# One ScalarE operation issued earlier among the bank copies of a gated attention stage

**Trace summary.** One profiled execution on the slowest core, in us unless ns is written; L12 is line 12 of the kernel. 1 busy time (PEld: TensorE's weight loads), 2 busy tenths in 40 slices (PEclk: granted clock), 3 DMA queues, 4 the chain that ended last, 5 costly groups with the idle time before them and its releaser, 6 DMA issues.

```text
span 1064.4 us, 16468 instructions
## 1 busy us (share of the span) xinstructions
PE 922.0 (87%) x6039; PEld 534.1 (50%) x6039; DVE 767.8 (72%) x1837; ACT 410.6 (39%) x678; POOL 349.0 (33%) x446
## 2 busy tenths in 40 slices
PE   7899999899999988788999994799999668988666
PEld 3434444443444466563444441455667447766345
DVE  5578888767666466778576669757666897788875
ACT  2345556554323343343433357132222334322233
POOL 6272323222313353332332330322121344333332
PEclk9899999999999977779999998799999898988768
DMA  5363122211000000000000000000000000000000
GB/s 133 86 181 94 47 68 59 71 31 74 0 1 1 1 1 2 1 2 1 1 1 1 1 0 1 3 1 1 1 1 1 1 1 1 2 1 2 0 11 30
DMA packets 11532, 24.34 MB, mean 23 GB/s; under 512 B 1323, under 2 KB 7635, under 8 KB 11315
## 3 DMA queue, kind: packets, MB, share of 16 engines
q1 hardware_dynamic: 11152, 22.30, 7.2%
q10 hardware_dynamic: 294, 0.91, 0.3%
HBM read 15.69 MB, written 7.34 MB: 22 GB/s over the span
## 4 chain that ended last, share of the span: by engine, by line
PE 60%; DVE 29%; issue 4%; POOL 4%; ACT 2%; DMA 0%; DVEq 0%; POOLq 0%; ACTq 0%
PE ps L1058 5%; PE ps L1065 4%; PE ps L1053 4%; PE ps L412 4%; PE ps L362 3%; PE ps L2700 2%; DVE a_MN L542 2%; PE ps L2106 2%; PE ps L382 2%; PE ps L2103 2%; DVE XN L159 2%; PE ps L1352 2%; DVE g_C L1862 2%; PE ps L938 2%; PE ps L1077 1%
## 5 line engine op out<-in xcount | busy, mean ns | idle before, releaser
L542 DVE TENSOR_REDUCE a_MN<-ps 128x1 f32<-128x384 f32 (+3 forms) x154 | 93.2, 637 | 24.9 <-PE ps L365 23.3
L1281 POOL TENSOR_TENSOR f_Y<-f_Y,f_TT 128x512 f32<-128x512 f32 x48 | 61.0, 1271 | 131.6 <-DVE f_TT L1137 131.6
L1229 ACT ACTIVATE f_HH<-ps,pack_zero 128x512 f32<-128x512 f32 x64 | 44.1, 688 | 94.6 <-PE ps L1053 94.5
L666 ACT ACTIVATE a_PT<-ps 128x1024 f32<-128x1024 f32 x56 | 57.4, 1026 | 58.3 <-PE ps L382 58.1
L112 POOL TENSOR_TENSOR rs<-t,mhalf 128x4 f32<-128x4 f32 x36 | 37.2, 1032 | 128.3 <-DVE t L95 126.9
L1058 PE MATMUL ps<-f_XS,pack_zero 128*128 128x512 f32 x128 | 73.0, 652 | 0.0
L1137 DVE SCALAR_TENSOR_TENSOR f_TT<-ps,pack_zero,f_X 128x512 f32<-128x512 f32 x64 | 47.8, 747 | 33.8 <-PE ps L1065 33.4
L1065 PE MATMUL ps<-f_HH,pack_zero 128*128 128x512 f32 x128 | 66.3, 600 | 5.0 <-DVE f_TT L1137 5.0
L1053 PE MATMUL ps<-f_XS,pack_zero 128*128 128x512 f32 x128 | 67.4, 608 | 0.7 <-DVE f_XS L1021 0.7
L2445 PE MATMUL ps<-pack_one,XNT 128*128 128x352 f32 x128 | 52.8, 561 | 12.8 <-ACT XNT L182 7.0
L362 PE MATMUL ps<-a_KS,a_QS 72*128 72x128 bf16 (+3 forms) x224 | 53.9, 303 | 8.5 <-DVE a_MN L542 7.6
(11 more groups left out here) (334 smaller groups left out, 2185.6 us busy)
## 6 DMA issues: line engine op xcount, KB each, us to landing
scratch<-a_parts SPq DMA_DIRECT2D x16, 384.0 KB, 3.3
a_QS<-scratch SPq DMA_DIRECT2D x14, 288.0 KB
a_KS<-scratch SPq DMA_DIRECT2D x42, 96.0 KB
pack_one<-in_one SPq DMA_DIRECT2D x1, 2694.5 KB, 9.4
pack_zero<-in_zero SPq DMA_DIRECT2D x3, 884.5 KB, 4.5
X<-in_x SPq DMA_DIRECT2D x4, 256.0 KB, 10.1
out_x<-X SPq DMA_DIRECT2D x4, 256.0 KB, 2.1
a_QS<-a_MT SPq DMA_DIRECT2D x42, 4.0 KB
```

Of the source, the lines that this page charges most:

```text
L542: dve.tensor_reduce(M.a_MN[:, n % 2, ti, h0:h0 + k], bank(M, M.bank["a_max", n, jj], 128 * (ti + 1) * k).rearrange("p (a c) -> p a c", a=k ...
L666: act.activation(M.a_PT[:, c % 8, 0:1024], M.ps[:, a * 512:a * 512 + 1024], ACT.Exp).then_inc(made.sem, made.tick(n, hh))
L1281: pool.tensor_tensor(M.f_Y[:, i, :], M.f_Y[:, i, :], M.f_TT[:, u % 3, :], ALU.add).then_inc(made.sem, made.tick(n, u))
```

**Starting point.**

- median of 3 runs: 1070.32 us (1066.29 to 1070.92)
- time of the profiled execution: 1066.29 us
- span of the profiled execution: 1064.4 us
- mean granted TensorE clock: 0.914
- busy PE / DVE / ACT / POOL: 922.0 / 767.8 / 410.6 / 349.0 us
- chain that ended last: PE / DVE / POOL / ACT: 60% / 29% / 4% / 2% of the span
- ScalarE head copies `pack_zero<-ps` L2262, step `q_e<-q_e` L1688: about 0.60 us each, 0.71 us each

**Computes.**

```python
def _L1_attn_a_ref(x, Wq, Wk, Wv, Wa, ba, Wo, gamma, beta):
    ...
    def step(S, inp):
        q_t, k_t, v_t, a_t = inp
        S = a_t[..., None] * S + k_t[..., None] * v_t[..., None, :]
        o_t = jnp.einsum('bhji,bhj->bhi', S, q_t)
        return (S, o_t)
    ...
    out = jnp.moveaxis(outs, 0, 1).reshape(Bx, Tx, D_INNER) @ Wo
    return out + residual

def fp4_quant_dequant(x):
    shape = x.shape
    xb = x.reshape(shape[:-1] + (shape[-1] // BLOCK, BLOCK))
    scale = jnp.max(jnp.abs(xb), axis=-1, keepdims=True) / 6.0
    scale = jnp.maximum(scale, jnp.float32(1e-12))
    xn = xb / scale
    idx = jnp.searchsorted(_MID, jnp.abs(xn))
    q = _GRID[idx] * jnp.sign(xn) * scale
    return q.reshape(shape)
```

**Patch.** In ScalarE's program of the tiled gated stage, `quant_steps` for b - 1 is issued ahead of the four head copies of b, and no longer behind the second of them. The instructions, their operands and their semaphores are the same, and the other engines' programs are untouched.

```diff
--- before.py
+++ after.py
@@ -2270,10 +2270,10 @@
             key_squares(act, S, M, b + 1)
             query_factors(act, S, M, b + 1)
             norms_copy(act, S, M, b + 1)
+        if b:
+            quant_steps(act, S, M, 5, b - 1)
         for j in range(4):
             heads(b, j)
-            if b and j == 1:
-                quant_steps(act, S, M, 5, b - 1)
             if more and j:
                 turned(b + 1, j - 1)
         if b:
```

**After the run.** New time over old: 1.008, so slower.

| | before | after |
|---|---|---|
| median of 5 runs each | 1070.17 us (1066.29 to 1070.92) | 1077.23 us (1075.22 to 1077.60) |
| ratio | 1 | 1.008 (95% interval 1.0059 to 1.0100) |
| time of the profiled execution | 1066.29 us | 1078.66 us |
| mean granted TensorE clock of that execution | 0.914 | 0.904 |

What follows compares the result with a forecast made beforehand. The prediction took TensorE to set the pace in the tiled gated stage. Its terms, 0 + 0 + 4.6 + 1.7 = +6.3 us, took 1070.3 us to 1076.6 us, range 1072.0 to 1079.5.

Steps and rivals of the forecast that it cites:

- Step 1: ScalarE's quantizer step for b = 1 and 2: its input is there, it moves into idle time, gain zero.
- Step 2: b = 3: head copies stand behind the step, so TensorE's heads(3, 2) starts near 814.7, a stall of 4.6 us.
- Step 3: TensorE behind the b = 3 stall: granted clock falls as after idling over 844:848, adding 1.7 us.
- strongest way to the other side: TensorE keeps full clock through the b = 3 stall: only 4.6 us lost, 1074.9 us; chance of within 0.5%: 0.35.

**Why the prediction was right on the outcome and missed on the clock's size.**

The prediction said slower by 0.6%, to 1076.6 us; measured were 1077.23 us, and a ratio of 1.008. "The stretch" is the way on TensorE from the start of heads(3, 0) to the next stage's first product, and "the step" is ScalarE's one activation for the quantizer, on q_e. Point by point:

**The main cause.** The loss comes from b = 3 alone, where ScalarE waits for the quantizer's input while a finished head bank waits for its copy, and TensorE cannot start heads(3, 2). With the step early for b = 3 only, the stretch from heads(3, 0) to the next stage's first product took 26.68 us, as in the changed kernel (26.67), and the kernel was slower by a ratio of 1.011 (1.0072 to 1.0148). With the step early for b = 1 and 2 only it took 15.42 us, as in the kernel before, and the ratio was 1.0004 (0.9972 to 1.0035).

**Step 1, that the moves for b = 1 and 2 are free, was right.** q_e is ready before TensorE has finished the first heads. In the changed kernel ScalarE still waited 1.58 us for TensorE between the early step and the first copy, for b = 1 and for b = 2. There was no gain either, since VectorE reads the step's result behind mask products that wait for TensorE: for b = 1 it read it 6.64 us behind the start of heads(1, 0), before and after. From heads(1, 0) to heads(3, 0) TensorE took 65.61 us before and 65.60 us after.

**Step 2, the stall of 4.6 us, was right.** The rows of the kernel before show why b = 3 differs; they are TensorE's output product of b = 1 and the start of heads(2, 0), the output product of b = 2, and VectorE's last operation on the step's input for b = 3:

```profile
757.03 3.73 PE L2117 MATMUL ps<-pack_one,pack_zero 128*128 128x128 f32 x32
...
779.36 1.09 PE L2106 MATMUL ps<-h_PP,h_V 128*64 128x128 f32 x16
...
796.11 3.73 PE L2117 MATMUL ps<-pack_one,pack_zero 128*128 128x128 f32 x32
...
812.90 0.43 DVE L1683 TENSOR_SCALAR q_e<-q_v 128x512 int32<-128x512 int32 x1 [1.17 <-POOL q_v L1712]
```

Without a further batch element TensorE has no keys and queries to compute ahead of the heads, so heads(3, 0) began 9.79 us behind the output product of b = 2 (796.11 to 805.90), where heads(2, 0) began 22.33 us behind that of b = 1. The step's input came sooner too, but not by as much: VectorE's last operation on it began 16.8 us behind the output product, against 20.8 us (757.03 to 777.80). So it began 1.6 us ahead of heads(2, 0), and 7.0 us behind the start of heads(3, 0).

The change did not move that input: the step for b = 3 began 7.47 us behind heads(3, 0), before (805.90 to 813.37) and after (807.99 to 815.46), and all that changed is who stands behind it. The first head copy began 0.63 us after the step, and TensorE started heads(3, 2) 4.56 us later than before, counted from heads(3, 0).

**Step 3, that the stall would also cost clock, was right in kind and wrong in size.** I had put the work lost to a low clock behind the stall at 1.7 us, from another place in the trace, where 4 us of idleness were followed by 3 to 4 us at a low clock. It was 6.7 us: 4.52 us in heads 2 and 3 and 2.17 us in the output product. The granted clock stood at 0.50, the level of 1.2 GHz, for 16 us after TensorE resumed. With the stall filled by 20 useless products the clock stayed at 1.00 and the stretch was 19.97 us, so the 4.55 us of wait and the 6.70 us of clock part cleanly. The wrong term was the length of the slow spell, which I had copied from a place where other products followed. What ran in it changed its length. With 12 useless 128x128 products put between the stall and heads(3, 2), the clock was back about 6 us after TensorE resumed, and the stretch became shorter (25.44 us) with more work in it. That rests on one profiled execution.

On this the Trainium skill, "TensorE: Matmul & The Clock Gate", section "What's actually happening", says that the slow clock is the default state and that activity releases it. The trace agrees as far as this: idleness took the clock from 1.00 to 0.50, and products of one kind brought it back sooner than those of another. The Trainium skill, "TensorE: Matmul & The Clock Gate", section "Terms", puts the penalty of a throttled time at about that time multiplied by one minus the clock ratio. For 16 us at one half that is an estimate of 8 us. The rows show 6.7 us, and they decide. For 0.79 us of that time TensorE waited for ScalarE's copy, as it did at the full clock; where the rest of the difference lies was not sought.

**The prediction's strongest way to the other side, that TensorE keeps its full clock through the stall, did not occur,** but the filled stall shows its price: the stretch 4.55 us longer than before, and a ratio of 1.003 (0.9997 to 1.0063). The ratio lies within half a per cent, its interval does not quite.

**What stays open.** The stretch lost 11.25 us, where the prediction had 4.6 + 1.7 = 6.3 us, and the ratio of 1.008 says 8.6 us (6.3 to 10.7). That the predicted total lies so near the measured one is luck: the term for the clock was about four times too small, and the total came out below the stretch's loss. With the step early for b = 3 only the total was 7.7 to 15.8 us more, which does hold 11.25. Whether something behind the stretch gives 2 to 3 us back is not shown. In its first 65 us nothing does in the profiled executions: the eighth of GpSimd's operations on q_HQ began 65.3 us behind the stretch before the change and 65.6 us after it. The whole way behind the stretch took 243.1 us before and 242.1 us after in the profiled executions, but 248.3 us with the step early for b = 1 and 2 only, where the program from there on is the same, so chance alone makes 5 us there. The totals scatter likewise, and with the clock: 31 runs of the kernel before took from 1062.54 us at a mean granted clock of 0.921 to 1076.42 us at 0.902.

**What to carry to other kernels.**

An engine that runs in order gives everything behind an instruction the wait of that instruction. Before moving one forward, read for each turn of the loop when its input is finished, above all in the last turn, where work that used to fill the time ahead of it is missing. Here it was TensorE's work on the next keys and queries. Two of 3 turns had room, and the third lost 11.25 us of its stretch for an activation of 0.7 us. When a stall of TensorE is forecast, price the clock apart from the wait, from a place where products of the same kind follow, because what followed changed how long the low clock lasted here (16 us or about 6 us). If neither an early nor a late place is free, a place one instruction later may be nearly so: behind the first copy the same step cost 1.40 us.

**What the runs showed of the hardware that was not expected.**

- The head products (lines 2103 and 2106, float32, those of line 2106 with 64 columns of weights) ran at a granted clock of 1.00 for over 10 us where the clock was high when they began (805.90 to 816.44, before the change). Where it was at 0.50 when they began, it stayed there through all of them: 10.9 us in two profiled executions (816.72 to 827.62, and 812.01 to 822.91).
- A wait of TensorE of 1.33 us left the clock at 1.00, and one of 4.48 us was followed by 0.50. The limit between them was not sought.
- At half the clock the work did not take twice as long: heads 2 and 3 with their last copy took 11.68 us against 7.16 us (1.63 times), the output product 5.99 us against 3.81 us (1.57 times, its end already at the full clock).
- Useless products on an idle TensorE paid for themselves: 20 of them in the stall made the stretch 6.70 us shorter than idling did (19.97 us against 26.67).
